# A Mamba layer between two mixtures of experts: eight weight staging buffers, filled ahead of the second half's activations, and expert tiles that follow the first table

**Profiler page.** The page is one execution under the profiler, slowest core; times in us unless marked ns, Lnnn a source line. Parts: engine busy times, 40 slices in busy tenths (PEclk is TensorE's granted clock), DMA queues, the critical chain, the costliest instruction groups (busy, mean ns, idle before and its releaser), DMA issues.

```text
span 1194.4 us, 41728 instructions
## 1 busy us (share of the span) xinstructions
PE 948.2 (79%) x14928; PEld 809.6 (68%) x14928; DVE 864.5 (72%) x2762; ACT 778.5 (65%) x1829; POOL 553.6 (46%) x611
## 2 busy tenths in 40 slices
PE   1125999999828999999998999999843599998890
PEld 1014999899826777777777777777632599997790
DVE  6577774444528999999989999999878677444645
ACT  3254766666537888888888887887542475765560
POOL 5454675333422444444443444454248667533240
PEclk9999999999958999999999999999975799999996
DMA  9656677444344556666655666665424466647857
GB/s 248 207 189 166 139 136 152 100 102 99 85 101 90 108 111 123 118 118 124 124 114 107 116 124 113 120 122 103 80 61 122 120 136 150 139 104 146 180 134 234
DMA packets 205962, 154.24 MB, mean 129 GB/s; under 512 B 122753, under 2 KB 172929, under 8 KB 205633
## 3 DMA queue, kind: packets, MB, share of 16 engines
q0 software_dynamic: 41952, 72.86, 29.3%
q1 hardware_dynamic: 156896, 72.39, 26.8%
q10 hardware_dynamic: 6912, 6.32, 2.0%
HBM read 41.37 MB, written 56.10 MB: 82 GB/s over the span
## 4 chain that ended last, share of the span: by engine, by line
DVE 31%; PE 22%; SPq 17%; issue 12%; DMA 9%; POOL 5%; ACT 3%; ACTq 1%; DVEq 0%; POOLq 0%
SPq L706 9%; PE bank L773 8%; PE bank L786 8%; DVE lake L1053 7%; DVE arena L1114 4%; SPq L708 3%; POOL disp L663 2%; DMA arena<-in_w 2%; DVE q_ L1032 2%; DVE lake L1059 2%; PE bank L1443 2%; ACT lake L1323 2%; DVE lake L1093 2%; DVE lake L1081 1%; DMA lake<-turned_y 1%
## 5 line engine op out<-in xcount | busy, mean ns | idle before, releaser
L724 POOL DMA_INDIRECT ychosen<-arena,didx x156 | 157.4, 1009 | 209.1 <-ACT arena L836 106.7
L773 PE MATMUL bank<-arena,weights 128*128 128x128 f16 x3744 | 238.7, 221 | 14.5 <-DMA arena<-disp 12.0
L786 PE MATMUL bank<-weights,arena 128*128 x1872 | 231.2, 274 | 9.9 <-DVE arena L889 9.6
L773 PEld LDWEIGHTS bank<-arena,weights 128*128 x3744 | 223.8, 99 | 21.4 <-issue 18.0
L786 PEld LDWEIGHTS bank<-weights,arena 128*128 128x128 f16 x1872 | 176.8, 98 | 30.2 <-issue 11.7
L889 DVE TENSOR_TENSOR arena<-arena 128x512 f16<-128x512 f32 x156 | 108.1, 694 | 120.8 <-ACT arena L829 116.6
L821 ACT ACTIVATE arena<-bank 128x512 f32<-128x512 f32 x156 | 93.1, 597 | 145.5 <-PE bank L773 131.4
L663 POOL DMA_INDIRECT disp<-lake,sloti x128 | 133.5, 1043 | 61.7 <-issue 35.1
L1053 DVE SCALAR_TENSOR_TENSOR lake<-lake,vec 128x128 f32<-128x128 f32 x480 | 128.7, 345 | 0.0
L1199 POOL DMA_DIRECT2D lake<-turned_y x32 | 27.9, 871 | 189.8 <-DMA turned_y<-lake 189.8
L825 ACT ACTIVATE arena<-arena 128x512 f16<-128x512 f32 x156 | 98.3, 630 | 5.0
(11 more groups left out here) (177 smaller groups left out, 2054.4 us busy)
## 6 DMA issues: line engine op xcount, KB each, us to landing
arena<-in_w SPq DMA_DIRECT2D x16, 512.0 KB, 5.9
yg<-ychosen SPq DMA_DIRECT2D x32, 256.0 KB, 2.8
X<-yg POOLq DMA_DIRECT2D x64, 128.0 KB, 3.6
arena<-lake SPq DMA_DIRECT2D x128, 64.0 KB, 3.2
lake<-lake POOLq DMA_DIRECT2D x32, 256.0 KB, 4.0
turned_y<-lake SPq DMA_DIRECT2D x128, 64.0 KB, 1.8
lake<-turned_y POOLq DMA_DIRECT2D x32, 256.0 KB, 4.1
lake<-ychosen SPq DMA_DIRECT2D x32, 256.0 KB, 3.7
```

Source lines behind the costliest of these rows:

```text
L724: pool.indirect_dma_start(ychosen, bass.IndirectOffsetOnAxis(ap=didx[:, t % NIDX:t % NIDX + 1], axis=0), ysb[n % YB][:, :], None).then_inc ...
L773: mm = pe.matmul(o, chunk(where, 2 * ("hl".index(w) * WN + c * HID + m * P), P), v, start=c == 0 and n_ == 0, stop=c == KD - 1 and n_ == 2)
L786: mm = pe.matmul(down_ps(n), x, chunk(where, 2 * ((2 + "hl".index(w)) * WN + c * D), D), start=c == 0 and n_ == 0, stop=c == KH - 1 and n_ ...
```

**Timings so far.**

- median of three runs: 1194.22 us
- the profiled execution's own time: 1196.2 us
- its span in the profile: 1194.4 us
- TensorE matmul busy: 948.2 us (79%)
- VectorE busy: 864.5 us (72%)
- ScalarE busy: 778.5 us (65%)
- GpSimd busy: 553.6 us (46%)
- mean granted TensorE clock, share of full speed: 0.947

**Task.**

```python
def ffn(x, router_w, w1, w2):            # E=8 experts, H=512, K=2
    logits = jnp.einsum('btd,ed->bte', x, router_w)
    top_vals, top_idx = jax.lax.top_k(logits, K)
    top_w = jax.nn.softmax(top_vals, axis=-1)
    h = jnp.square(jax.nn.relu(jnp.einsum('nd,edh->enh', xf, w1)))
    y = jnp.einsum('enh,ehd->end', h, w2)
    y_sel = y[idx_f, jnp.arange(N)[:, None]]
    return jnp.einsum('nk,nkd->nd', w_f, y_sel)

x = x + 0.5 * ffn(layernorm(x), router_w, w1, w2)
x = x + mamba(layernorm(x), ...)         # conv of 4 taps, state of 16, 64 heads of 8, gate, rms norm, W_out
x = x + 0.5 * ffn(layernorm(x), router_w, w1, w2)
```

**Change tried.** There are eight staging buffers instead of three, laid over the memory that the tiles use later, so the first tile load now waits for the first three buffers' second use. On SyncE's queue eight chunks come first, then groups 4 and 5 of x, the other chunks, and last groups 6 and 7. The table is made ahead of group 3's weight splits. The expert tiles no longer wait for the ranks, placing and scatters of group 4, which are woven into them, and the other groups' pieces shift by a few tiles. The pad rows of the second half all go from ScalarE's queue, one behind each of tiles 27 to 34, instead of four from ScalarE at tile 24 and four from SyncE. The first half's combination in the second mixture starts four to six tiles later. VectorE's chains of dependent steps use one semaphore that counts up instead of nine with a count per tile; every step still waits for the one before it.

```diff
-NSTAGE = 3
+NSTAGE = 8
+XTH_FREE = 2 * (NSTAGE + 3)
...
@@ -71,26 +72,19 @@
     return t - ring if t >= ring else max(range(t % ring, TILES, ring))
 
 
-TABLE_STEPS = 24
 UNITS = 256
 
 
 class Chain:
 
 
-    def __init__(self, eng, sem, per_tile, before=0):
-        self.eng, self.sem, self.per, self.before = eng, sem, per_tile, before
-
-    def at(self, tile):
-        self.base, self.n = tile * self.per + self.before * self.per, 0
+    def __init__(self, eng, sem):
+        self.eng, self.sem, self.n = eng, sem, 0
 
     def link(self, ins):
         self.n += 1
         ins.then_inc(self.sem, 1)
-        self.eng.wait_ge(self.sem, self.base + self.n)
-
-    def done(self):
-        assert self.n == self.per, (self.n, self.per)
+        self.eng.wait_ge(self.sem, self.n)
...
-        stage_at = used[0]
...
         experts_end = used[0]
-        used[0] = stage_at
+        used[0] = 0
         stage = [carve(1024) for p in range(NSTAGE)]
...
-            def half_of_x(p):
-                for g in range(p * HG, (p + 1) * HG):
+            def groups_of_x(first, n):
+                for g in range(first, first + n):
...
-            half_of_x(0)
+            groups_of_x(0, HG)
             n = 0
             for v in views:
                 for c in range(NCHUNK):
                     if n == NSTAGE:
-                        half_of_x(1)
+                        groups_of_x(HG, 2)
                     if n >= NSTAGE:
                         sp.wait_ge(S("stage_used"), 2 * (n - NSTAGE + 1))
                     sp.dma_start(stage[n % NSTAGE].rearrange("p (c h) -> p c h", c=v[0].shape[1]), v[c])\
                         .then_inc(S(f"stage_in{n % NSTAGE}"), 16)
                     n += 1
+            groups_of_x(HG + 2, HG - 2)
...
-        def route_dve(dve, r):
+        def route_dve(dve, r, chain):
             g0 = r * NG
-            cs = Chain(dve, S("stats_chain"), 2, g0)
-            cc = Chain(dve, S("choose_chain"), 9, g0)
-            cr = Chain(dve, S("rank_chain"), 4, g0)
-            cw = Chain(dve, S("weight_chain"), 2, g0)
...
@@ -498,11 +477,12 @@
                 if g:
                     weights_of(g - 1)
                 yield ("place", g)
+                if g % HG == HG - 1:
+                    yield from table(g // HG)
                 if r == 0 and g < HG:
                     for k in range(g * 8, g * 8 + 8):
                         split_low(dve, k)
-                if g % HG == HG - 1:
-                    yield from table(g // HG)
+                    yield ("split", g)
                 if g == HG - 1:
                     start_count()
...
-        LATE = 14
+        LATE = 18
...
                 if t == 0:
-                    pads(sp, q, range(0, E, 2))
+                    if p == 0:
+                        pads(sp, q, range(0, E, 2))
                     sp.wait_ge(S("table"), q + 1)
...
+                    if n == 0:
+                        sp.wait_ge(S("stage_used"), XTH_FREE)
...
-        POOL_AT = {t: ("sent", 5 + (t - 3) // (2 * GT_), (t - 3) % (2 * GT_)) for t in range(3, 3 + 3 * 2 * GT_)}
+        SEND_AT = {HG: 5, HG + 1: 12, HG + 2: 19, HG + 3: 25}
+        POOL_AT = {at + i: ("sent", g, i) for g, at in SEND_AT.items() for i in range(2 * GT_)}
 
         def experts_store(pool, r, routing):
-            until(routing, ("sent", HG, 2 * GT_ - 1))
-            until(routing, ("power", NG - 1))
+            until(routing, ("sent", HG - 1, 2 * GT_ - 1))
...
-        PE_AT = {0: ("turned", 5), 2: ("logits", 5), 5: ("ranks", 5), 6: ("turned", 6), 8: ("logits", 6), 12: ("ranks", 6),
-                 13: ("turned", 7), 15: ("logits", 7), 19: ("ranks", 7)}
+        PE_AT = {3: ("ranks", 4), 5: ("turned", 5), 7: ("logits", 5), 10: ("ranks", 5), 12: ("turned", 6), 13: ("logits", 6),
+                 16: ("ranks", 6), 18: ("turned", 7), 19: ("logits", 7), 22: ("ranks", 7)}
...
-            until(routing, ("ranks", HG))
+            until(routing, ("logits", HG))
...
-        ACT_AT = {0: ("turned", 5), 2: ("rows", 6), 4: ("ratio", 5), 6: ("turned", 6), 9: ("rows", 7), 11: ("ratio", 6),
-                  13: ("turned", 7), 18: ("ratio", 7)}
-        PADS_AT = 24
+        ACT_AT = {1: ("rows", 5), 2: ("ratio", 4), 6: ("turned", 5), 8: ("rows", 6), 9: ("ratio", 5), 13: ("turned", 6),
+                  14: ("rows", 7), 15: ("ratio", 6), 19: ("turned", 7), 21: ("ratio", 7)}
+        PADS_AT = 27
...
-            until(routing, ("ratio", HG))
...
-                if s == PADS_AT:
-                    pads(act, 2 * r + 1, range(1, E, 2))
-                if r and s >= TILES + LATE + 8 and (s - TILES - LATE - 8) % 5 == 0 and (s - TILES - LATE - 8) // 5 < 4:
-                    store_rows(act, (s - TILES - LATE - 8) // 5)
-
-        DVE_AT = {0: ("stats", 7), 1: ("norm", 6), 3: ("choose", 5), 4: ("low", 6), 5: ("place", 5), 8: ("norm", 7),
-                  10: ("choose", 6), 11: ("low", 7), 12: ("place", 6), 17: ("choose", 7), 19: ("place", 7),
-                  20: ("table", 1, 0), 21: ("table", 1, 1), 22: ("table", 1, 2), 23: None}
-
-        def experts_dve(dve, r, routing):
-            ct = Chain(dve, S("place"), 3)
+                if PADS_AT <= s < PADS_AT + E:
+                    pads(act, 2 * r + 1, [s - PADS_AT])
+                late = s - TILES - LATE - 5
+                if r and 0 <= late < HT and late % 4 == 0:
+                    store_rows(act, late // 4)
+
+        DVE_AT = {0: ("norm", 5), 1: ("choose", 4), 3: ("low", 5), 4: ("place", 4), 6: ("stats", 7), 7: ("norm", 6),
+                  8: ("choose", 5), 10: ("low", 6), 11: ("place", 5), 13: ("norm", 7), 14: ("choose", 6), 16: ("low", 7),
+                  17: ("place", 6), 20: ("choose", 7), 22: ("place", 7), 23: ("table", 1, 0), 24: ("table", 1, 1),
+                  25: ("table", 1, 2), 26: None}
+
+        def experts_dve(dve, r, routing, chain):
...
-                ct.at(b)
...
-                ct.link(dve.tensor_tensor(other, x[:, :, 2], tabf[q % 2][:, t0:t0 + w], ALU.not_equal))
...
+                chain.link(dve.tensor_tensor(other, x[:, :, 2], tabf[q % 2][:, t0:t0 + w], ALU.not_equal))
...
-            until(routing, ("place", HG))
+            until(routing, ("split", HG - 1) if r == 0 else ("table", 0, 2))
...
-                if r and TILES + LATE - 4 <= s < TILES + LATE - 4 + HT:
-                    combine(dve, s - (TILES + LATE - 4))
+                if r and TILES + LATE - 2 <= s < TILES + LATE - 2 + HT:
+                    combine(dve, s - (TILES + LATE - 2))
```

More of the change, by code:

```diff
@@ L347, in stats @@
             def stats(g):
-                cs.at(g)
                 if r == 0:
@@ L354, in stats @@
                     m = dve.bn_stats(st[:, j * 6:(j + 1) * 6], Xk(g * GT_ + j))
-                cs.link(m)
+                chain.link(m)
                 for j in range(GT_):
                     m = dve.bn_aggr(row(mv, g * GT_ + j, 2), st[:, j * 6:(j + 1) * 6])
-                cs.link(m)
-                cs.done()
+                chain.link(m)
                 v = mv[:, :].rearrange("p (k two) -> p k two", two=2)[:, g * GT_:(g + 1) * GT_, 1]
@@ L385, in choose @@
             def choose(g):
-                cc.at(g)
                 dve.wait_ge(S("logit_ps"), 2 * g0 + pair(g, 1) + 1)
-                cc.link(dve.tensor_reduce(lg[:, :].rearrange("p (j e) -> p j e", e=E),
+                chain.link(dve.tensor_reduce(lg[:, :].rearrange("p (j e) -> p j e", e=E),
                                           logit_ps.rearrange("p (j two e) -> p j e two", two=2, e=E), AX.X, ALU.add))
@@ L392, in choose @@
                     m = dve.max(out=row(mx, j, E), in_=row(lg, j, E))
-                cc.link(m)
+                chain.link(m)
                 top = mx[:, :].rearrange("p (j e) -> p j e", e=E)
@@ L396, in choose @@
                 for j in range(GT_):
-                    cc.link(dve.max_index(row(ix, j, E), row(mx, j, E), row(lg, j, E)))
-                cc.link(dve.tensor_copy(ixf[:, :].rearrange("p (j two) -> p j two", two=2),
+                    chain.link(dve.max_index(row(ix, j, E), row(mx, j, E), row(lg, j, E)))
+                chain.link(dve.tensor_copy(ixf[:, :].rearrange("p (j two) -> p j two", two=2),
                                         ix[:, :].rearrange("p (j e) -> p j e", e=E)[:, :, 0:2]))
-                cc.link(dve.tensor_tensor(oh[:, :].rearrange("p (c e) -> p c e", e=E),
+                chain.link(dve.tensor_tensor(oh[:, :].rearrange("p (c e) -> p c e", e=E),
                                           const(C_IOTA).unsqueeze(1).to_broadcast([P, 2 * GT_, E]),
                                           ixf[:, :].unsqueeze(2).to_broadcast([P, 2 * GT_, E]), ALU.is_equal))
-                cc.link(dve.tensor_tensor(ohb[g % 2][:, :].rearrange("p (j e) -> p j e", e=E), oh4[:, :, 0], oh4[:, :, 1],
+                chain.link(dve.tensor_tensor(ohb[g % 2][:, :].rearrange("p (j e) -> p j e", e=E), oh4[:, :, 0], oh4[:, :, 1],
                                           ALU.add))
```

(90 more changed lines are left out.)

**Predicted.** It took VectorE's first-half routing, stopped for weights, to set the pace before the first tile, and TensorE to stay busy behind it. Sum: 1194.2 - 22 + 5 - 2 = 1175 us, range 1164 to 1185 us.

**Outcome.** The edit cost 1.2% of the run time.

The changed kernel takes 1211.63 us (median of 9 runs, 1206.06 to 1212.59), the kernel before beside it 1194.87 us. The ratio is 1.0125, with a 95% interval of 1.0108 to 1.0141: slower, where a gain of 19 us was forecast.

The account below looks back on a forecast made before the run.

Parts of the forecast that it names:

- The start: Before the first expert tile: VectorE's routing waits 28.4 us for weights; most goes, first matmul near 82 us, gain 22 us.
- The 3 us of wait for weights: Routing before the first tile: about 3 us of the 28.4 us wait remains, as the same bytes must come.
- That the DMA engines are full at first: First 40 us, share 1.01: if weights aren't sooner for this, about 10 us of gain remain, 1184 us.
- As the tiles behind it keep TensorE busy, it should reach the end: Expert tiles after the start: TensorE stays busy, so the 22 us gained at the start reaches the kernel's end.
- Given back at the half boundaries, 5 us: Both half boundaries: GpSimd's last scatter falls six tiles later, 2 to 3 us of stall each, 5 us in all.
- The strongest way to slower: Weights no sooner, and late scatters drain eight prefetched tiles at both boundaries, 8 us each: 1200 us; slower given 0.04.
- the 1 to 3 us that the pad rows were to give: Second half's pad rows, spread over eight tiles and off SyncE's queue: 1 to 3 us given back.

**Why the prediction was wrong.**

**The main cause.** The change also moved routing pieces of groups 4 to 7 (the second half of the tokens) among the expert tiles, and two of these pieces stand too close behind what they wait for. All that changed among and around the tiles cost about 37 us: with the new start alone, and those places, the pad rows and the combination put back, the kernel took 1170.12 us beside 1192.33 us for the kernel before (0.9815), while the whole change took 1.0125 times the kernel before, which would be 1207.2 us there (an estimate). Two orders make up 25.5 of the 37 us: with GpSimd's `rstd` (the reciprocal deviations of the layernorm) of group 7 moved ahead of the last five of group 4's eight scatters, and TensorE's logits of groups 6 and 7 two tiles behind their transposes and not one, the rest of the change as it was, the kernel took 1181.68 us.

**The start: right.** The prediction held that eight buffers and the earlier table bring the first tile to 82 us and save 22 us. The first tile came at 81.69 us. ScalarE had waited 25.7 us for weights before and waited no more. The new start, with the single chain semaphore, saved 22.2 us (1170.12 for 1192.33 us). The 3 us of wait for weights that the prediction left in didn't show. That the DMA engines are full at first didn't hold it up: their share is 1.01 in the first 40 us before and after, but after the change the next 42 us run at 0.90 and 266 GB/s, where the kernel before ran at 0.59 and 181 GB/s (40 to 104 us).

**"As the tiles behind it keep TensorE busy, it should reach the end": this step failed.** It took the tiles' own pace as given: the sum has 5 us for stalls at the half boundaries and nothing for waits among the tiles. The tiles took 21.0 us longer in the first mixture and 17.6 us in the second, with 14 small matmuls more beside 2946 in each. The diff shows how, and it wasn't followed:

- The kernel before computed all of GpSimd's `rstd` before its first store. The change drops that line, so the `rstd` of group 7 stands behind the store of tile 12 and eight scatters, while VectorE's norm of group 7 stands at tile 13. VectorE waited 11.34 us in the first mixture and 8.9 us at most in the second, with the tiles' own work behind it in its queue. That order mended alone, the wait fell to 2.3 us and the kernel took 1198.01 us, about 9 us less.
- The logits of groups 6 and 7 moved to one tile behind their transposes; before, they stood two behind. ScalarE's copy between them isn't done by then: TensorE paused about 1.75 and 0.55 us for it, twice in each mixture. The gap of two tiles put back alone gave 1194.85 us, about 12 us less.
- The first hangs on the second: norm waits for `rstd`, that for tile 12's store, that for TensorE behind its pauses. With the gap of two tiles alone the longest wait for `rstd` fell from 11.3 to 6.2 us. With the `rstd` order mended alone the pauses for the copy stayed. The edits save 9.2 and 12.4 us alone and 25.5 us together.
- Some of the pauses are followed by matmuls at the lower clock. After pauses of 2.3 us in all, 24 up matmuls took 2.74 us for 1.50 us and 12 down matmuls 2.76 for 1.47 us. In the first mixture's tiles 9.6 of the 21.0 us are TensorE's longer busy time. With the `rstd` order mended alone the granted clock of these tiles was 1.00 and the busy time 217.47 us for 225.99 us, though TensorE paused for the copy as before.

**Given back at the half boundaries, 5 us: the mechanism right, the size not settled.** It was expected that GpSimd's last scatter falls just ahead of the second half's first load and stalls TensorE 2 to 3 us at each boundary. TensorE waited 3.22 and 2.20 us there. But the kernel before had waited 1.82 and 0.76 us at the first of them, so the change added about 2.8 us of waits in the two. With the scatters of groups 5 to 7 six tiles later and nothing else changed against the new start alone, TensorE waited 2.54 us at the first boundary and 2.42 us at the second, where with the start alone it hadn't waited at the first and had waited 1.22 and 0.82 us at the second, and the ratio to the kernel before was 0.986 for 0.9815, with intervals that overlap.

**The strongest way to slower, 1200 us by late weights and eight prefetched tiles drained at both boundaries:** the right side and the wrong cause. The weights weren't late, and the drain at the boundaries is the smaller part.

**Left open.** Between the kernel with both orders mended (1181.68 us) and the one with the new start alone (1170.12 us) lie 11.6 us. They lie among the tiles, which took 225.16 and 237.59 us in the two mixtures for 218.58 and 231.26 us. Part may be the late scatters (2.53 us of wait at the first boundary), part group 4's ranks, for which TensorE waited 1.42 us behind the first tiles, with 0.76 us more for group 5's; neither was tried against the rest. Group 4's scatters among the tiles, the pad rows from ScalarE's queue alone and the later combination weren't tried one by one, and so the 1 to 3 us that the pad rows were to give weren't seen.

**What to carry to other kernels.**

When work of one stage is woven into another's loop by tables, follow for each piece who produces what it waits for, and behind which tile that producer stands in its own engine's program. Here a producer of only 1.04 us, placed behind the store of tile 12 for a consumer at tile 13, made VectorE wait 11.3 us, and TensorE stopped for 3.31 us behind it. Leave the slowest link of a hand-over (transpose, copy, matmul) its full time in tiles, and try a gain at the start with the loop's old order first: here the start alone was worth 22 us. Starting the tiles ahead of group 4 brought 1.3 us (the first tile came at 81.69 us, and at 82.98 us with group 4 ahead of it) and moved that group's work into the loop.

**What the runs showed of the hardware that was not expected.**

A short pause of TensorE can cost more than its length. In the changed kernel it paused 1.75 and 0.55 us with a few logits matmuls between, the granted clock averaged 0.79 and 0.53 of full speed in the two 5 us stretches from 125 us on, and the next 36 matmuls took 5.5 us for 3.0 us. By these durations it is the lower of the two levels, 1.2 GHz for 2.4 GHz. The Trainium skill ("TensorE: Matmul & The Clock Gate", Part 1) names two states of the gate, half and full rate, and says that the throttled one is the default, which activity releases. The durations agree roughly: 2.74 us and 1.50 us for the same 24 matmuls. The windows of the changed kernel:

```profile
120.00:125.00 5.00, 5.00 (x74) 4.79 (x72) 3.73 (x13) 2.44 (x6) 3.93 (x4) 1.00 0.63 144
125.00:130.00 5.00, 2.29 (x31) 1.80 (x30) 1.25 (x5) 3.23 (x5) 2.90 (x3) 0.79 0.63 150
130.00:135.00 5.00, 5.00 (x40) 4.20 (x38) 0.00 (x0) 1.61 (x3) 0.00 (x0) 0.53 0.38 70
```

The clock doesn't always fall, though, and the length of the pause doesn't tell. With `rstd` moved ahead and nothing else, the same pauses of 1.75 and 0.56 us at the same place were followed by the 24 matmuls in 1.51 us. After a wait of 2.53 us at the half boundary, in the kernel with both orders mended, they took 1.51 us, after one of 2.54 us in another run 2.69 us, and after the 2.20 us in the changed kernel's second mixture 2.71 us. The 12 down matmuls behind VectorE's late norm took 2.74 us after a wait of 3.31 us, and 1.50 us after one of 3.59 us when the changed kernel was measured again. So a pause of 2 to 4 us may cost up to some 2.5 us more at the lower clock (5.5 us for 3.0 us above), or nothing.
